# Gate chain through PSUM, 1024-wide C products, moved places and an overlapped start in a Mamba-plus-experts kernel

## What was changed

The gate chain on VectorE goes from 19 links to 12. The logits get their bias on ScalarE, on the way out of their bank. The comparisons and the masked copies of the logits are kept in the PSUM bank that the turned logits land in, not in SBUF; the two selection masks and the short vectors stay in SBUF. e2, the exponential of the difference of the two best logits, is taken by ScalarE straight from the two maxima, one column per row block, and 1+e2 there as well. The three last joins of the masks with the shares go to GpSimd. The product with C is one GpSimd instruction of 128x1024 for a unit of two steps, not two of 128x512; there are three slots of 1024 for it in place of five of 512, and its turns on TensorE come one step later. Most job places, some banks, and the steps between a job and its taking are other numbers, and some of the z and expert jobs come in three parts, not two. At the start the weights of the input projection are loaded and joined first, the rest has semaphores of its own, and the first LayerNorm stands ahead of the weight work on each engine. Copies of the gates' turned rows go to two places of partition 0 and 32, so ScalarE has two copies there and not one.

```diff
-TURN_LAG = (7, 7, 6, 6) + (5,) * 28
+TURN_LAG = (8, 8, 7, 7) + (6,) * 28
 X_BANKS, JOB_BANKS = 2, 4
-PROD_SLOTS = 5
+PROD_SLOTS = 3
...
-Q_XNT = ((0,), (1,))
-Q_YG = ((3,), (6,), (12,), (15,))
-Q_GT = (21,)
-Q_XC = ((5, 6), (14, 15), (16, 17), (21, 22))
-Q_Z = ((7, 8), (10, 11), (19, 20), (24, 25))
-Q_LOGIT = (17, 18)
-Q_LOGIT_TURN = (30,)
-Q_OUT = ((27, 28), (36, 37), (38, 39), (43, 44))
-Q_XD = (31, 32, 33, 34)
-Q_BC = (38,)
-Q_DT = ((39,), (41,), (47,), (53,))
-Q_DUT = ((53,), (56,))
-Q_DUT_LATE = ((1,), (10,))
-Q_MOE = ((2, 3), (4, 5), (12, 13), (23, 24), (29, 30), (41, 42), (46, 47), (48, 49), (49, 50), (50, 51), (54, 55), (56, 57), (58, 59), (59, 60), (60, 61), (61, 62))
-
-Q_ACC = (39, 7)
-Q_GATE_Y = (4, 7, 13, 16)
-Q_EDGE = (17, 18, 19, 20, 21)
-Q_EDGE_ADD = 25
+Q_XNT = ((0,), (2,))
+Q_YG = ((0,), (6,), (12,), (14,))
+Q_GT = (23,)
+Q_XC = ((6, 7), (13, 15), (18, 19), (20, 22))
+Q_Z = ((3, 5, 7), (7, 8, 9), (18, 19, 20), (22, 23))
+Q_LOGIT = (16, 17)
+Q_LOGIT_TURN = (25,)
+Q_OUT = ((26, 27), (35, 37), (36, 39), (41, 45))
+Q_XD = (29, 30, 31, 33)
+Q_BC = (39,)
+Q_DT = ((42,), (42,), (49,), (52,))
+Q_DUT = ((54,), (56,))
+Q_DUT_LATE = ((0,), (9,))
+Q_MOE = ((1, 3), (4, 5), (10, 12, 13), (23, 24, 25), (27, 28, 30), (40, 43), (46, 47, 48), (47, 48, 49), (49, 50), (51, 52), (54, 55), (55, 56, 57), (57, 58), (58, 59), (60, 61), (60, 62))
+
+Q_ACC = (39, 8)
+Q_GATE_Y = (2, 5, 18, 20)
+Q_EDGE = (13, 14, 15, 16, 17)
+Q_EDGE_ADD = 24
 Q_SILU = 29
-Q_TOP2 = tuple(range(32, 45))
-Q_E2 = 48
-Q_SHARE = (50, 51, 52, 53, 54, 55)
-Q_STATS = (24, 25, 26, 27)
-Q_AGGR = 31
-Q_NORM = 32
-Q_LOAD_X, Q_STORE_C, Q_LOAD_RES = 6, 38, 48
+Q_LINK = (62, 65, 68, 69, 70, 73, 74, 75, 77, 79, 81, 93)
+Q_GATE_POOL = 44
+Q_E2 = 40
+Q_STATS = (27, 27, 28, 29)
+Q_AGGR = 29
+Q_NORM = 29
+TAKE_XN, SPLIT_XN, TAKE_XC, FIRST_TAP, LAST_TAPS, TAKE_Z = 3, 2, 2, 1, 3, 3
+TAKE_LOGIT, TAKE_XD, SPLIT_XD, TAKE_BC, TAKE_DT, TAKE_DUT, TAKE_GT = 4, 2, 2, 2, 4, 1, 4
+CLAMP, LN, MAX, TIMES_U = 1, 5, 5, 8
+TAKE_YG, TAKE_OUT, TAKE_MOE = 1, 1, 1
+Q_LOAD_X, Q_STORE_C, Q_LOAD_RES = 15, 52, 61
...
-BANK = {**numbered(XNT, (0, 2)), (LOGIT, 0): 3, (LOGIT_TURN, 0): 3, **numbered(XC, (2, 0, 2, 3)),
-        (XDBL, 0): 1, (BC, 0): 3, **numbered(DELTA, (1, 3, 1, 3)), **numbered(DUT, (2, 1)), **numbered(DUT_LATE, (1, 0)),
-        (GT, 0): 0, **numbered(YG, (0, 0, 2, 1)), **numbered(OUT, (0, 0, 2, 2)), **numbered(Z, (3, 1, 1, 1)),
-        **numbered(MOE, (3, 1, 3, 2, 2, 0, 0, 2, 3, 0, 0, 2, 0, 1, 2, 3))}
+BANK = {**numbered(XNT, (2, 1)), (LOGIT, 0): 0, (LOGIT_TURN, 0): 1, **numbered(XC, (3, 3, 2, 3)),
+        (XDBL, 0): 3, (BC, 0): 3, **numbered(DELTA, (1, 3, 1, 3)), **numbered(DUT, (2, 1)),
+        **numbered(DUT_LATE, (1, 1)), (GT, 0): 0, **numbered(YG, (0, 1, 2, 2)), **numbered(OUT, (0, 0, 2, 2)),
+        **numbered(Z, (0, 2, 1, 1)), **numbered(MOE, (3, 2, 0, 2, 2, 0, 0, 2, 3, 0, 0, 2, 0, 1, 0, 3))}
...
-        prod = sb("prod", [P, PROD_SLOTS, CT])
+        prod = sb("prod", [P, PROD_SLOTS, HK, CT])
...
+        prep_jobs = ([turn_in(m, half) for m in range(KT) for half in range(2)]
+                     + [join_in(i, half) for i in range(KT) for half in range(2)]
...
+                     + [(join_bias, b_xz[:], lambda bank: bank[:, 0:ET])] + [turn_fc2(m) for m in range(KT)]
+                     + [join_out(a) for a in range(DT)])
...
+            for dst, src in in_loads:
+                sp.dma_start(dst, src).then_inc(w_in_loaded, 16)
             sp.wait_ge(consts_set, N_MEMSETS)
             for dst, src in loads:
                 sp.dma_start(dst, src, allow_slow_non_contiguous=True).then_inc(w_loaded, 16)
-            _, behind_last = around(steps)
-            over_chunks(sp, lambda: steps(Chunk(-1, 1), has_back=False, has_steps=False), steps, behind_last)
+            for dst, src in exp_loads:
+                sp.dma_start(dst, src).then_inc(w_exp_loaded, 16)
...
-            def multiply_c(ck, i):
-
-                m, kk = i // HK, i % HK
-                pool.wait_ge(scan_done, ck.count(STEPS, i + 1))
-                if kk == 0:
-                    pool.wait_ge(c_loaded[C_SLOT[m]], ck.count(C_LOADS[C_SLOT[m]], 16 * (m // C_SLOTS + 1)))
-                wait(pool, prod_turned, ck.count(STEPS, unit_before(PROD_SLOT, i) + 1))
-                pool.tensor_tensor(prod[:, PROD_SLOT[i], :], h[:, m % H_SLOTS, kk, :], c_wide[:, C_SLOT[m], :],
-                                   ALU.mult).then_inc(prod_ready, 1)
+            def multiply_c(ck, m):
+
+                pool.wait_ge(scan_done, ck.count(STEPS, HK * (m + 1)))
+                pool.wait_ge(c_loaded[C_SLOT[m]], ck.count(C_LOADS[C_SLOT[m]], 16 * (m // C_SLOTS + 1)))
+                wait(pool, prod_turned, ck.count(STEPS, HK * (unit_before(PROD_SLOT, m) + 1)))
+                pool.tensor_tensor(prod[:, PROD_SLOT[m], :, :], h[:, m % H_SLOTS, :, :],
+                                   c_wide[:, C_SLOT[m], :].unsqueeze(1).to_broadcast([P, HK, CT]), ALU.mult).then_inc(prod_ready, 1)
...
+            def join_gates(f, link):
+
+                k1, k2 = (gw[:, i, :, :] for i in range(2))
+                e2, share = (gs[:, i, :].unsqueeze(2).to_broadcast([P, TB, NE]) for i in (4, 6))
+                if link == 0:
+                    pool.wait_ge(gate_chain, f.count(N_GATE, N_GATE))
+                    pool.tensor_tensor(k2, k2, e2, ALU.mult).then_inc(gates_set, 1)
+                elif link == 1:
+                    pool.wait_ge(gates_set, f.count(3, 1))
+                    pool.tensor_tensor(k1, k1, k2, ALU.add).then_inc(gates_set, 1)
+                else:
+
+                    wait(pool, gT_ready, f.count(N_GT, -N_GT))
+                    pool.wait_ge(gates_set, f.count(3, 2))
+                    pool.tensor_tensor(gates[:, f.part, :, 0:NE], k1, share, ALU.mult).then_inc(gates_set, 1)
...
+            first_norm, first_front, behind_last = around(steps)
+            first_norm()
+            pool.wait_ge(w_loaded, 16 * N_LOADS)
+            pool.wait_ge(A_exp, 1)
+            pool.tensor_scalar(A[:], A[:], -1.0, 1.0, ALU.mult, ALU.mult).then_inc(consts_set, 1)
...
-                    act.wait_ge(gate_chain, f.count(N_GATE, len(Q_TOP2)))
-                    act.activation(gs[:, 4, :], gs[:, 3, :], ACT.Exp).then_inc(e2_ready, 1)
-                if q == Q_XD[-1] + 3:
+                    act.wait_ge(gate_chain, f.count(N_GATE, N_TOP2))
+                    for t in range(TB):
+                        act.activation(gs[:, 4, t:t + 1], gs[:, 0, t:t + 1], ACT.Exp, bias=gs[:, 2, t:t + 1],
+                                       scale=-1.0).then_inc(e2_ready, 1)
+                    act.wait_ge(e2_ready, f.count(TB + 1, TB))
+                    act.activation(gs[:, 5, :], gs[:, 4, :], ACT.Identity, bias=gates[:, 0, 0, NE:NE + 1]).then_inc(e2_ready, 1)
...
+            act.wait_ge(consts_set, N_MEMSETS)
+            first_norm()
+            for i, (_, dst, src) in enumerate(prep_jobs):
+                if i == XD_AT:
+                    act.wait_ge(w_loaded, 16 * N_LOADS)
+                    act.activation(A[:], A[:], ACT.Exp).then_inc(A_exp, 1)
+                    act.copy(w_gate[:, 0, :, :], s_gate).then_inc(gate_split, 1)
+                if i == FC2_AT:
+                    act.wait_ge(w_exp_loaded, 16 * KT)
+                    for k in range(KT):
+                        act.copy(w_exp[:, 0, k, :], s_exp[k]).then_inc(exp_split, 1)
+                act.wait_ge(prep_filled, i + 1)
+                act.copy(dst, src(ps_x[i % 2])).then_inc(prep_copied, 1)
+
+            act.wait_ge(exp_split, 2 * KT)
...
-            def top2(f, q):
...
+            def top2(f, link):
+
+
+                bank = bank_of((LOGIT_TURN, 0))
+                lg, eq, r, l2 = (bank[:, i * TB * NE:(i + 1) * TB * NE].rearrange("p (t e) -> p t e", t=TB) for i in range(4))
+                k1, k2 = (gw[:, i, :, :] for i in range(2))
+                best, first, second, total, share = (gs[:, i, :] for i in (0, 1, 2, 5, 6))
+                order = prio[:].to_broadcast([P, TB, NE])
+
+                def each(col):
+                    return col.unsqueeze(2).to_broadcast([P, TB, NE])
+
+                if link == 0:
                     dve.wait_ge(front_filled, front_count(f, (LOGIT_TURN, 0)))
-                    wait(dve, e2_ready, f.count(1))
...
+                if link == 4:
+
+                    wait(dve, gates_set, f.count(3))
+                if link == 11:
+                    dve.wait_ge(e2_ready, f.count(TB + 1, TB + 1))
+                wait(dve, gate_chain, f.count(N_GATE, link))
+                if link == 0:
+                    dve.tensor_reduce(best, lg, AX_X, ALU.max).then_inc(gate_chain, 1)
+                elif link == 1:
+                    dve.tensor_tensor(eq, lg, each(best), ALU.is_equal).then_inc(gate_chain, 1)
+                elif link == 2 or link == 8:
+                    dve.tensor_tensor(r, eq, order, ALU.mult).then_inc(gate_chain, 1)
+                elif link == 3 or link == 9:
```

(127 more changed lines are left out.)

161 lines of the change are left out of this document (54 added, 107 removed).

## The program it belongs to

```python
def reference(x, ...):
    xn = _layernorm(x, axis=-1)
    return x + _L0_attn_ref(xn, ...) + _L0_ffn_ref(xn, ...)

# in _L0_attn_ref
    h = x @ fc1_w.T + fc1_b
    xc, z = jnp.split(h @ in_proj_w.T, 2, axis=-1)
    u = jax.nn.silu(causal_conv4(xc) + conv_b)
    dt_low, Bm, Cm = jnp.split(u @ x_proj_w.T, [dt_rank, dt_rank + d_state], axis=-1)
    dt = jax.nn.softplus(dt_low @ dt_proj_w.T + dt_proj_b)
    def step(hstate, t):
        dA = jnp.exp(dt_t[..., None] * A)
        hstate = dA * hstate + (dt_t * u_t)[..., None] * B_t[:, None, :]
        y_t = jnp.einsum('bdn,bn->bd', hstate, C_t)
    y = (scan of step + u * D) * jax.nn.silu(z)
    return (y @ out_proj_w.T) @ fc2_w.T + fc2_b

# in _L0_ffn_ref
    gates = jax.nn.softmax(x_flat @ Wg + bg, axis=-1)
    topk_gates, topk_idx = jax.lax.top_k(gates, 2)
    topk_gates = topk_gates / jnp.sum(topk_gates, axis=1, keepdims=True)
    out = jnp.sum(selected_expert_rows * topk_gates[:, :, None], axis=1)
```

## Where the time went without the edit

| what | before |
| --- | --- |
| median of 3 runs | 4034.13 us (4028.87 to 4034.68) |
| the profiled execution | 4031.79 us, span 4030.0 us |
| busy: TensorE, VectorE, GpSimd, ScalarE | 3707.4, 3691.7, 3657.7, 3305.2 us |
| shares of the span | 92%, 92%, 91%, 82% |
| DMA queue of the loads and stores | 26.2% of 16 engines' span |
| chain of waits that ended last | TensorE 58%, issue 15%, GpSimd 11%, VectorE 10%, ScalarE 3% |
| VectorE idle before the scan, by releaser | TensorE 148.7 us, ScalarE 44.0, GpSimd 17.0 |
| GpSimd idle before the C product, by releaser | VectorE 164.0 us, TensorE 64.0 |
| start of the first weight turn on TensorE | 27.56 us |
| start of the first turn of normalised rows on TensorE | 65.22 us |
| end of the last weight split on VectorE, then the first LayerNorm | 58.7 us |

### Profiler output for the unedited kernel

How to read it: one execution, slowest core, us unless ns; L and a number is a source line. 1 busy time by engine, 2 the same in 40 slices (tenths; PEclk the granted TensorE clock), 3 DMA queues, 4 the chain that set the end, 5 groups by cost and what they waited for, 6 DMA issues and landing times.

```text
span 4030.0 us, 92878 instructions
## 1 busy us (share of the span) xinstructions
PE 3707.4 (92%) x24616; PEld 3072.4 (76%) x24616; DVE 3691.7 (92%) x4936; ACT 3305.2 (82%) x6297; POOL 3657.7 (91%) x4442
## 2 busy tenths in 40 slices
PE   4899999999999999999999999999999999999998
PEld 2777777777777777777777777777777777777777
DVE  2999999999999999999999999999999999999996
ACT  2988888888888887888878888888888888888885
POOL 1899999999999999999999999998999999999997
PEclk8999999999999999999999999999999999999999
DMA  2222222222222222223222222222222222222222
GB/s 68 74 80 84 86 86 80 87 78 86 84 82 87 79 84 83 87 79 88 80 83 85 83 85 81 81 86 84 80 88 79 86 84 85 82 83 81 80 83 66
DMA packets 210661, 331.03 MB, mean 82 GB/s; under 512 B 25449, under 2 KB 78194, under 8 KB 210082
## 3 DMA queue, kind: packets, MB, share of 16 engines
q1 hardware_dynamic: 210082, 324.37, 26.2%
HBM read 306.46 MB, written 17.83 MB: 80 GB/s over the span
## 4 chain that ended last, share of the span: by engine, by line
PE 58%; issue 15%; POOL 11%; DVE 10%; ACT 3%; DVEq 1%; POOLq 0%; SPq 0%; DMA 0%; ACTq 0%
PE ps_j L1108 26%; PE ps_x L1226 16%; PE ps_a L1237 13%; POOL prod L681 6%; DVE h L1050 5%; POOL xb L695 2%; PE ps_j L1197 2%; DVE u L978 1%; POOL wide L666 1%; DVE xnT L996 1%; DVE acc L1038 1%; POOL dt L659 1%; ACT dA L857 1%; ACT xb L834 1%; POOL state L704 1%
## 5 line engine op out<-in xcount | busy, mean ns | idle before, releaser
L681 POOL TENSOR_TENSOR prod<-h,c_wide 128x512 f32<-128x512 f32 x2048 | 2638.6, 1293 | 249.6 <-DVE h L1050 164.0
L1050 DVE TENSOR_TENSOR_SCAN h<-dA,state,ps_x 128x512 f32<-128x512 f32 x2048 | 2586.5, 1270 | 232.8 <-PE ps_x L1226 148.7
L857 ACT ACTIVATE dA<-dt,A 128x512 f32<-128x512 f32 x2048 | 1468.0, 717 | 146.8 <-DVE h L1050 126.3
L834 ACT ACTIVATE xb<-duT,bc 128x256 f32<-128x256 f32 x3072 | 1431.5, 499 | 110.6 <-PE ps_x L1226 108.9
L1226 PE MATMUL ps_x<-ident,xb 128*128 128x128 f32 x8192 | 1255.8, 276 | 161.8 <-DVE h L1050 72.9
L1226 PEld LDWEIGHTS ps_x<-ident,xb 128*128 128x128 f32 x8192 | 975.8, 141 | 549.1 <-issue 194.5
L1237 PE MATMUL ps_a<-ident,prod 128*128 128x128 f32 x8192 | 1210.2, 273 | 25.3 <-ACT yT L847 24.6
L1237 PEld LDWEIGHTS ps_a<-ident,prod 128*128 128x128 f32 x8192 | 954.8, 141 | 32.0 <-issue 31.2
L1108 PE MATMUL ps_j<-w_exp,xnT 128*128 128x512 f32 x3072 | 924.1, 417 | 0.8 <-ACT duT L820 0.8
L1108 PEld LDWEIGHTS ps_j<-w_exp,xnT 128*128 128x128 f32 x3072 | 520.6, 190 | 67.6 <-ACT duT L820 1.1
L1108 PE MATMUL ps_j<-xnT,w_xz 128*128 128x512 f32 x1536 | 482.8, 423 | 22.7 <-DVE xnT L996 20.3
(11 more groups left out here) (125 smaller groups left out, 2533.0 us busy)
## 6 DMA issues: line engine op xcount, KB each, us to landing
c_wide<-c_rows SPq DMA_DIRECT2D x1024, 256.0 KB, 3.1
xin<-in_L_attn_x_dram SPq DMA_DIRECT2D x32, 512.0 KB, 4.8
acc<-in_L_attn_x_dram SPq DMA_DIRECT2D x32, 512.0 KB, 4.2
out_dram<-acc SPq DMA_DIRECT2D x128, 128.0 KB, 1.7
h<-in_L_attn_in_proj_w_dram SPq DMA_DIRECT2D x1, 1024.0 KB
dt<-in_L_ffn_We_dram SPq DMA_DIRECT2D x1, 1024.0 KB
u<-in_L_ffn_We_dram SPq DMA_DIRECT2D x1, 1024.0 KB
c_rows<-small SPq DMA_DIRECT2D x32, 32.0 KB, 2.6
```

What stands on the lines that cost most here:

```text
L681: pool.tensor_tensor(prod[:, PROD_SLOT[i], :], h[:, m % H_SLOTS, kk, :], c_wide[:, C_SLOT[m], :], ALU.mult).then_inc(prod_ready, 1)
L834: act.activation(xb[:, XB_SLOT[m], t, :], duT[:, t, half * HD:(half + 1) * HD], ACT.Identity, scale=bc[:, ck.part, t, n:n + 1]).then_inc(x ...
L857: act.activation(dA[:, q % DT, :], dt[:, ck.part, k, :], ACT.Exp, scale=A[:, k, n:n + 1]).then_inc(dA_ready, 1)
L1050: dve.tensor_tensor_scan(h[:, m % H_SLOTS, kk, :], dA[:, q % DT, :], ps_x[X_SLOT[q]][:], state[:, slot_before(ck), n, k:k + 1], ALU.mult, ...
```

## Forecast, written ahead of the run

The prediction took a ring of VectorE, GpSimd and TensorE as the bound, with TensorE becoming the limit at 114 us a chunk. 4034 less 145 for steady chunks and 25 for the start gave about 3860 us, range 3775 to 3945.

## Timing with the edit

New time over old: 0.9401, so faster.

The changed kernel takes 3790.26 us (3788.73 to 3791.91, 4 runs) against 4031.78 us for the kernel before beside it, a ratio of 0.9401 with a 95% interval of 0.9385 to 0.9417: 241.5 us less. The profiled execution took 3790.3 us, its span is 3788.5 us. From the starts of the scans the three parts of the span are: up to the first scan 107.0 us before and 84.8 after (22 us less), first to last scan 3895.2 and 3676.5 (219 us less), and behind the last scan 27.8 and 27.2.

What follows compares the result with a forecast made beforehand.

Steps and rivals of the forecast that it cites:

- 145 us for the steady chunks: Steady chunks: 4 to 5 us less per chunk, 145 us in all, as TensorE's idle time closes.
- the ring: Steady stretch: TensorE and GpSimd wait for scans, VectorE for turned inputs; each is busy 93 to 94 per cent.
- links with both operands in SBUF mostly wait for GpSimd: VectorE gate links: 1.04 to 1.15 us with both operands in SBUF, 0.16 reading PSUM; the excess is mostly waiting.
- twelve links cost 65 us and not 268: VectorE gate chain: twelve links of 0.16 to 0.19 us replace nineteen, 200 us less, 6.3 us a chunk.
- The forecast saving of 150 to 200 us: GpSimd products with C: 1024-wide ones save 0.15 to 0.2 us each over 1024; joins give back about 22 us.
- TensorE as the limit: Steady chunks: TensorE keeps its work, becomes the limit at 114 us a chunk, and gains only as its idle time closes.
- The start: Before the first scan: early LayerNorm and input weights let the first front begin near 40 us, not 65: 25 us.
- The way to the other side: TensorE and h buffers wait for products once per unit: 0.2 us in 1024 units, about 4060 us; slower had chance 0.04.

Runs made afterwards that it cites:

- e2: Not a run: a value in the gate chain, the exponential of the difference of the two best logits, taken by ScalarE in the changed kernel.

## Review

### Why the prediction came out right, and what it had mis-sized

The forecast was 3860 us with a range of 3775 to 3945 and a gain of 174 us; the kernel took 3790.26 us, 241.5 less (ratio 0.9401, 0.9385 to 0.9417). The direction and the range held; one term of the sum, 145 us for the steady chunks, was too small (they gave 219), and the reason given for it was only half of what the runs show.

**The main cause.** The time fell because three things came together: job places that let the engines of the ring work with less waiting, a gate chain that no longer waits for GpSimd, and GpSimd products of double width. On the kernel before, neither of the last two pays by itself. From the first scan to the last the kernel took 3895.2 us before and 3676.5 after. With the new places and the overlapped start alone, the old gate chain and products kept, the stretch took 3796.8 us; the new chain added to that gave 3784.3, and the wide products on top 3676.5. With the old places the new chain and the wide products together gave 3841.8, the chain alone 3976.4, the wide products alone 3953.4. So 98 of the 219 us are there with the places only, 53 with the work taken away only, and the other 67 only with both. "Places" stands here for all that moved: job places, banks, the steps between a job and its taking, jobs in three parts, and later turns of the products; which of these carries the 98 us was not tested.

**What the places do.** The prediction read the ring of waits by averages over a chunk: 115 us of VectorE's work, 114 of GpSimd's and TensorE's, in 122 us. It gave the moved places no term of their own. Step by step the kernel before is uneven: steps 16 to 19 took 9.03 us, steps 20 to 23 took 5.54 and 24 to 27 took 8.96, with VectorE idle for at most 0.10 us in each of these groups, and in the 16 steps ahead of them VectorE idled 3.2 us. Two convolutions had their taps in neighbouring steps there. After the change the three groups take 6.74, 7.44 and 7.89 us, and VectorE's idle time in the first 16 steps is 0.03; with the places alone it is 1.0. With two banks for turned inputs TensorE cannot run far ahead of a VectorE burst; that this is why a burst in one group shows as idle time in another was not tested by itself. With the places alone all three engines rose from 93 to 94 per cent of a steady stretch to 96. The range held in part by luck: with the old places the same two cuts and the same start took 3955 us, outside it, and the sum had no term for what the new places added.

**The gate chain.** The forecast was that links with both operands in SBUF mostly wait for GpSimd, and that twelve links cost 65 us and not 268. They cost 66 us, and VectorE's busy time fell by 196 us where 200 was forecast. It read 1.04 to 1.15 us for such a link, which are the three longest of the nineteen; others with two SBUF operands took 0.17 to 0.78 us in the same view, and the sum was right because it went by the 268 us of all. With the twelve links kept but their intermediate results back in SBUF, one link went from 0.19 to 2.03 us and the kernel took 3865 us, 75 more; every execution above 0.25 us of the links that then had two SBUF operands began while a GpSimd instruction ran and ended within 0.1 us of its end. The Trainium skill's page "SBUF — State Buffer" says in its section "Who interferes with whom" that a VectorE instruction with two SBUF inputs contends with a GpSimd instruction that reads SBUF, and that the port pair they share is an exclusive lock. The traces agree for these: reductions, with one input, stayed at 0.16 us, and on the kernel before the wide products lengthened two old links from 0.51 and 0.27 us to 1.99 and 1.92. But not every link with two SBUF inputs was long (three of five stayed at 0.16 to 0.22 us), and the old link that adds 1 to e2 has one SBUF input and went from 0.49 to 1.58 us.

**The wide products.** The forecast saving of 150 to 200 us less 22 for the joins was right in the rows: a unit went from two times 1293 ns to 2391, 190 us of busy time in all, and the joins cost 24; GpSimd's whole busy time fell by 133. What the forecast did not see is that the products lengthen the old links: with the old chain and old places they made the kernel slower, 4090 us; VectorE's busy time rose by 111 us, and GpSimd waited 163 us for a free product slot and not 64. Nor did it see how much they are worth with the new places and chain: 108 us of the body, where GpSimd had been as full as TensorE (96%) and VectorE had not (92%). With the new places they pay with the twelve links in SBUF too: that kernel took 3865 us, and the one with narrow products and the links in PSUM 3897.

**TensorE as the limit: the mis-sized term.** The prediction said that TensorE keeps its work, 114 us of a chunk, and follows only as far as its idle time closes; it took 4 to 5 us a chunk, 145 us in all, and gave no reason for that share. It was 7.0 us a chunk, 219 us. In the steady stretch TensorE's idle time went from 36.8 of 560 us to 11.6, that is from 8.1 to 2.4 us of a chunk, and its busy time from 114.5 to 113.2 us with the same matmuls. So TensorE did become the fullest engine (98%), but much closer to the floor than assumed. With the old places the assumption would have been too generous: the chunk took 121.2 us, not 122.6, a gain of 1.4.

**The start.** Forecast 25 us; the first turn of normalised rows came 24.3 us earlier and the first scan 22.2 us.

**The way to the other side.** It was that TensorE and the h buffers wait for the double products once per unit, and that the time ends near 4060 us. That wait is not in the trace: in the whole run TensorE stood idle for 1.7 us before the turns of the products, and VectorE 0.4 us for a product before a scan. A slower kernel was near all the same, by other ways: 4090 us with the products alone, through longer links and scarcer slots, and 4105 us with the chain alone. In the latter VectorE worked 152 us less, but waited 325 us and not 149 for turned inputs. Its loss stands in the last 20 steps of a chunk, 42.83 us and not 39.89: VectorE stood longer at each of the 13 loop turns (4.8 us in the mean, not 2.4), TensorE waited longer in step 52 for inputs from GpSimd (70 us in all, not 48), and behind these stops the granted clock fell to 1.2 GHz for 134 us of the body, not 28. These, and the closer places of its links, were not tested apart.

### What to carry to other kernels

Where several engines in a ring are each busy for more than nine tenths, taking work from one of them is worth what the order of the others lets through: measure busy and idle time by steps, not by the average of a chunk, and place the jobs anew together with the cut. A change to one engine can lengthen the instructions of another, so test the parts of a change alone and in pairs; here two parts that lost 58 and 81 us alone were, on top of the right places, worth 120 together. Short VectorE instructions beside a busy GpSimd were better off here with at least one operand in PSUM.

### What the runs showed of the hardware that was not expected

At the end of each loop turn VectorE stands still, and how long depends on its program. Timeline lines of the kernel before and of the changed one at such a turn:

```profile
590.75 2.45 DVE L1050 TENSOR_TENSOR_SCAN h<-dA,state,ps_x 128x512 f32<-128x512 f32 x2 [2.45 <-POOL state L704]
```

```profile
542.07 2.45 DVE L1094 TENSOR_TENSOR_SCAN h<-dA,state,ps_x 128x512 f32<-128x512 f32 x2 [4.54 <-POOL state L719]
```

In the kernels with the old chain the stop is 2.3 to 3.5 us, in the five with twelve links 3.9 to 5.8, whatever the places and products: the mean went from 2.4 us before to 4.4 in the changed kernel, about 26 us in 13 turns that come with the new chain. With links as many and stops as long (4.8 us) the changed kernel with two narrow products keeps a mean granted clock of 0.992, so the longer stop alone does not bring the clock down as far as 0.979. The releaser named in the two lines is not the cause: in the kernel with the chain alone the same stop is put down to issue, with every other engine waiting for VectorE. The Trainium skill's page "Runtime: NRT & Kernel Launch" says in its section "Instruction fetch mechanics" that a taken branch to a target outside the loaded pages forces a fetch before the engine goes on. A stop at every loop turn agrees with that, and so do the instruction transfers: on the DMA queue of instructions (q14) 5 to 7 packets of 8 KB start about each turn of the changed kernel, from 3 us before the stop to 1 us behind it, and otherwise one in 15 us; in the kernel before it is 5 at each turn. For which engine they are the trace does not tell; why twelve links make it longer than nineteen, no run here shows.
